# The last two passes of an expert's second layer, block by block, with a signal for each of the first blocks

### Which function is being tuned?

```python
x = x + attention(layernorm(x))                     # 4 x 1024 tokens, 512 wide
x_flat = layernorm(x).reshape(-1, 512)              # 4096 tokens
gates = softmax(x_flat @ gating_w)                  # 8 experts, the best 2 for each token
...                                                 # weights w_eff, at most 1280 rows for an expert
buf = buf.at[flat_e, pos_scatter].set(x_flat[flat_t], mode='drop')
h = jnp.maximum(jnp.einsum('ecd,edh->ech', buf, w1) + b1[:, None, :], 0.0)   # 512 -> 2048
out_e = jnp.einsum('ech,ehd->ecd', h, w2) + b2[:, None, :]                   # 2048 -> 512
out_flat = jnp.zeros_like(x_flat).at[flat_t].add(gathered * w_eff[:, None])
return x + out_flat
```

### Which lines change?

In the last step but one of a tile (step 16) TensorE now first turns half 2 of the next rows, and then runs passes 14 and 15 of the second layer together, block by block: both passes of block 0, both of block 1, and so on. Before, it ran pass 14, the turn, and pass 15, each pass over all blocks. Blocks 0 and 1 raise a new semaphore when they are complete, and VectorE's bias adds of these two wait for it; the others wait for the last product as before. POOL waits for each block's scaled rows, where it waited for those of all four. The number of matmuls is the same.

```diff
--- before.py
+++ after.py
@@ -311,7 +311,7 @@
         adds_done = n_("adds_done")
         et_full, et_split_hi, et_ready = n_("et_full"), n_("et_split_hi"), n_("et_ready")
         h_full, h32_done, h_split_hi, h_ready = n_("h_full"), n_("h32_done"), n_("h_split_hi"), n_("h_ready")
-        mm2_done = n_("mm2_done")
+        mm2_done, y_full = n_("mm2_done"), n_("y_full")
         y_read, y_done = n_("y_read"), n_("y_done")
         ctx.enter_context(pb)
 
@@ -508,9 +508,9 @@
 
             def add_rows(g):
 
-                pool.wait_ge(y_done, BT * (g + 1))
-                carry(pool)
                 for h in range(BT):
+                    pool.wait_ge(y_done, BT * g + h + 1)
+                    carry(pool)
                     nc.gpsimd.indirect_dma_start(
                         out=out, out_offset=bass.IndirectOffsetOnAxis(ap=tab_s[:, h, 0:1].bitcast(I32), axis=0),
                         in_=ys[:, h, :], in_offset=None, compute_op=ALU.add,
@@ -854,7 +854,10 @@
                 dve.wait_ge(b2_landed, 16 * (e + 1))
                 dve.wait_ge(adds_done, g + 1)
                 for h in range(BT):
-                    dve.wait_ge(mm2_done, MC * (g + 1) + 4)
+                    if h < 2:
+                        dve.wait_ge(y_full, 2 * g + h + 1)
+                    else:
+                        dve.wait_ge(mm2_done, MC * (g + 1) + 4)
                     ve_.tensor_tensor(ys[:, h, :], y_bank[h][:], b2_cur[:], ALU.add).then_inc(y_read, 1)
 
             def hidden(g, mm):
@@ -1331,6 +1334,12 @@
                 product(h_bank[s % 2][:, 0:P * blocks], lambda k: (w1_hi[:, k, cols], w1_lo[:, k, cols]),
                         lambda k: (et_hi[:, k, 0:P * blocks], et_lo[:, k, 0:P * blocks]), KC).then_inc(h_full, 1)
 
+            def block_product(n, h):
+
+                toks = slice(P * h, P * (h + 1))
+                return product(y_bank[h][:], lambda k: (h_hi[:, n % 4, toks], h_lo[:, n % 4, toks]),
+                               lambda k: (w2_hi[:, n, :], w2_lo[:, n, :]), 1, first=(n == 0), last=(n == MC - 1))
+
             def second_layer(e, g, n, blocks):
 
                 if n % 2 == 0:
@@ -1339,10 +1348,19 @@
                 if n == 0:
                     pe.wait_ge(y_read, BT * g + 1)
                 for h in range(blocks):
-                    toks = slice(P * h, P * (h + 1))
-                    ins = product(y_bank[h][:], lambda k: (h_hi[:, n % 4, toks], h_lo[:, n % 4, toks]),
-                                  lambda k: (w2_hi[:, n, :], w2_lo[:, n, :]), 1, first=(n == 0), last=(n == MC - 1))
+                    ins = block_product(n, h)
                 ins.then_inc(mm2_done, 1)
+
+            def second_layer_end(e, g, blocks):
+
+                pe.wait_ge(w2_ready, PAIRS * e + PAIRS)
+                pe.wait_ge(h_ready, MC * g + MC + 2)
+                for h in range(blocks):
+                    block_product(MC - 2, h)
+                    ins = block_product(MC - 1, h)
+                    if h < 2:
+                        ins.then_inc(y_full, 1)
+                ins.then_inc(mm2_done, 2)
 
             def tile(e, g, blocks):
                 for s in range(MC + LAG):
@@ -1350,10 +1368,11 @@
                         first_layer(e, g, s, blocks)
                     if s == TURN:
                         rows_turned(g + 1, 0)
-                    if s >= LAG:
+                    if LAG <= s < MC:
                         second_layer(e, g, s - LAG, blocks)
                     if s == MC:
                         rows_turned(g + 1, 2)
+                        second_layer_end(e, g, blocks)
 
             def counts(b):
 
@@ -1491,11 +1510,13 @@
                 if s == EARLY_NEXT:
                     pe.wait_ge(cum_read, B)
                     rows_turned(1, 0)
-                second_layer(0, 0, s - LAG, BT)
+                if s < MC:
+                    second_layer(0, 0, s - LAG, BT)
                 if s == 3:
                     counts(B - 1)
                 if s == MC:
                     rows_turned(1, 2)
+                    second_layer_end(0, 0, BT)
             pe.wait_ge(plan_ready, 1)
 
             with pe.Fori(0, E) as e:
```

### What did one profiled run look like?

One profiled execution on the slowest core, in us unless ns is written; L12 is line 12 of the kernel. 1 busy time (PEld: TensorE's weight loads), 2 busy tenths in 40 slices (PEclk: granted clock), 3 DMA queues, 4 the chain that ended last, 5 costly groups with the idle time before them and its releaser, 6 DMA issues.

```text
span 2087.2 us, 28714 instructions
## 1 busy us (share of the span) xinstructions
PE 2020.4 (97%) x10096; PEld 1750.4 (84%) x10097; DVE 931.5 (45%) x1766; ACT 597.7 (29%) x890; POOL 422.6 (20%) x472
## 2 busy tenths in 40 slices
PE   7999999997999999999999999999999999999996
PEld 6788888876779989998889888888998888888995
DVE  5455556566832463345233533342346235235332
ACT  3333333321321341234122422231224124124221
POOL 1012123335621211221121121120211111110221
PEclk9999999998999999999999999999999999999998
DMA  6212122154202440244022421330234124224221
GB/s 181 75 52 81 61 81 68 50 172 126 73 22 41 111 116 20 40 111 116 21 41 50 141 55 31 120 89 7 40 72 140 34 70 136 40 63 139 45 40 20
DMA packets 114878, 156.10 MB, mean 75 GB/s; under 512 B 28032, under 2 KB 60928, under 8 KB 114816
## 3 DMA queue, kind: packets, MB, share of 16 engines
q1 hardware_dynamic: 93216, 112.13, 16.9%
q0 software_dynamic: 21600, 43.16, 11.4%
HBM read 113.15 MB, written 42.10 MB: 74 GB/s over the span
## 4 chain that ended last, share of the span: by engine, by line
PE 90%; DVE 3%; issue 2%; ACT 1%; POOL 1%; DMA 1%; SPq 0%; ACTq 0%; DVEq 0%; POOLq 0%
PE bank L1287 28%; PE bank L1289 28%; PE bank L1288 28%; PE bank L1306 2%; PE bank L1295 2%; PE bank L1469 1%; PE bank L1457 1%; PE bank L1444 1%; POOL slot_table L528 0%; DMA xr<-_attn_hidden_states_dram 0%; DVE et_lo L850 0%; DVE w_lo L838 0%; ACT w_hi L629 0%; ACT h L659 0%; DMA xb<-_attn_hidden_states_dram 0%
## 5 line engine op out<-in xcount | busy, mean ns | idle before, releaser
L864 DVE CAST h_hi<-h 128x512 fp32r<-128x512 f32 x320 | 142.1, 444 | 841.1 <-ACT h L659 841.0
L659 ACT ACTIVATE h<-bank,b_cur 128x512 f32<-128x512 f32 x320 | 220.1, 688 | 993.9 <-PE bank L1289 993.7
L1287 PE MATMUL bank<-et_hi,w_hi 128*128 128x384 f32 (+1 forms) x1280 | 457.5, 357 | 12.6 <-issue 7.9
L1289 PE MATMUL bank<-et_hi,w_lo 128*128 128x384 f32 (+1 forms) x1280 | 456.3, 356 | 0.0
L1288 PE MATMUL bank<-et_lo,w_hi 128*128 128x384 f32 (+1 forms) x1280 | 455.0, 356 | 0.0
L1289 PE MATMUL bank<-w_hi,h_lo 128*128 128x512 f32 x1072 | 420.9, 393 | 0.0
L1287 PE MATMUL bank<-w_hi,h_hi 128*128 128x512 f32 x1072 | 420.6, 392 | 0.0
L1288 PE MATMUL bank<-w_lo,h_hi 128*128 128x512 f32 x1072 | 420.2, 392 | 0.0
L514 POOL DMA_INDIRECT out_dram<-ys,tab_s x80 | 132.8, 1660 | 1018.7 <-ACT ys L646 1000.4
L1287 PEld LDWEIGHTS bank<-et_hi,w_hi 128*128 128x128 f32 x1280 | 241.4, 189 | 42.7 <-issue 14.3
L1288 PEld LDWEIGHTS bank<-et_lo,w_hi 128*128 128x128 f32 x1280 | 241.3, 189 | 24.8
(11 more groups left out here) (186 smaller groups left out, 2214.8 us busy)
## 6 DMA issues: line engine op xcount, KB each, us to landing
w_raw<-L_ffn_w_dram SPq DMA_DIRECT2D x128, 512.0 KB, 3.4
xb<-_attn_hidden_states_dram SPq DMA_DIRECT2D x32, 256.0 KB, 2.7
xr<-_attn_hidden_states_dram SPq DMA_DIRECT2D x32, 256.0 KB, 3.3
out_dram<-x SPq DMA_DIRECT2D x32, 256.0 KB, 3.5
normed<-x1n SPq DMA_DIRECT2D x32, 256.0 KB, 3.5
normed<-zrow SPq DMA_DIRECT2D x1, 2048.0 KB, 8.2
out_dram<-zrow SPq DMA_DIRECT2D x1, 2048.0 KB, 13.3
b_cur<-L_ffn_b_dram SPq DMA_DIRECT2D x8, 256.0 KB, 3.0
```

The source lines that it names most:

```text
L659: nc.scalar.activation(h32[:, mm % 2, :], h_bank[mm % 2][:], ACT.Relu, bias=b1_cur[:, mm:mm + 1]) \
L864: ve_.tensor_copy(h_hi[:, mm % 4, :], h32[:, mm % 2, :]).then_inc(h_split_hi, 1)
L1287: mm_(out_, lh, rh, start=(first and c == 0), stop=False)
L1289: ins = mm_(out_, ll, rh, start=False, stop=(last and c == n - 1))
```

### How long did it take before?

| what | value |
|---|---|
| time, median of 3 runs | 2091.21 us (2087.82 to 2092.98) |
| the profiled execution's own time | 2088.93 us |
| its span | 2087.2 us |
| TensorE busy (PE) | 2020.4 us, 97% |
| VectorE busy (DVE) | 931.5 us, 45% |
| ScalarE busy (ACT) | 597.7 us, 29% |
| GpSimd busy (POOL) | 422.6 us, 20% |
| chain that ended last, share on PE | 90% |
| second-layer products (each of the three lines) | 1072, 392 to 393 ns each |
| mean granted TensorE clock | 0.991 |

### What was predicted before the run?

TensorE was taken to bound the experts, busy 97% of the span. Waits of 27.6 us at the turns, less 4.5, 1.2 and 1, gave +21 us: 2111 us, between 2099 and 2119, slower at 0.90.

### Faster or slower?

Change in run time: +0.72%.

| what | before | changed |
|---|---|---|
| time, median of 6 runs | 2089.44 us (2087.53 to 2092.98) | 2105.55 us (2103.41 to 2107.19) |
| span of the profiled execution | 2087.2 us | 2105.4 us |
| mean granted TensorE clock in it | 0.991 | 0.988 |

The ratio is 1.0072, with a 95% interval of 1.0062 to 1.0082: the change makes the kernel slower, by 15 us (0.0072 x 2089.44). The forecast was 2111 us, between 2099 and 2119.

A forecast was written before the change was run, and what follows sets the result against it.

The forecast's parts named there:

- The price of the wait in tiles that split no weights: At the turn, et_lo ends near 1602.1: 1.26 us lost in each of 7 three-block tiles, 0.58 in each of 5 four-block.
- The price in the tiles that do split weights: At the turn in an expert's last tile: 2.08 us lost in each of 6 three-block tiles, 1.70 with four blocks.
- this give-back: Starts of the next tile that waited for ScalarE behind the bias adds give back 1.2 us.
- all other gaps at changes of expert: TensorE's other gaps at expert changes, up to 3 us each, may absorb some delay; 1 us counted.
- That step of the forecast: The first tile splits weights too, so its turn was priced like an expert's last tile, among 2 four-block tiles at 1.70 us.
- The kernel's end: Behind the last matmul, with two blocks already away, two bias adds (1.3 us) and two issues (3.5) leave: about 4.5 us saved.
- 27.6 us of waits: Losses at the turns over all tiles: 6 x 2.08 + 2 x 1.70 + 7 x 1.26 + 5 x 0.58 us.
- 6.7 of savings: Set against the waits: 4.5 us at the kernel's end, 1.2 from waits for ScalarE, 1 from gaps at expert changes.

### Why the forecast of a slower kernel was right, and where its terms were off

**The cause.** Rows are worked in tiles of three or four blocks of 128 rows; an expert's last tile also splits weights of the next expert into high and low parts. Near a tile's end TensorE transposes the second half of the next tile's rows (the turn). TensorE runs the matmuls in the program's order, and the turn waits for VectorE's et_lo, the low part of the first half, which is ready 3.2 to 4.3 us behind the last product of the first layer. Before, two passes of the second layer stood between the two (4.2 us with three blocks); the change left one (2.1 us) and ran the other behind the turn. (A pass is one sixteenth of a layer's products for a tile.) The number of matmuls is the same, but TensorE now stands at each of the 20 turns (in the profile it is idle for 2.21 us from 1617.49 to 1619.70, with pass 14 behind the turn), 25.1 us in all where it was 1.1. Three runs show that this is the cause. With only this move made, and every pass, signal and wait as before, the kernel took 2111.85 us against 2090.0. With pass 14 put back ahead of the turn and the rest of the change kept it took 2086.39. With TensorE's changed order kept and et_lo made ahead of pass 15's hidden features it took 2080.07.

**The price of the wait in tiles that split no weights: right.** The forecast took pass 13's end and VectorE's row of work from one tile of the trace and moved them against each other: 1.26 us for each of 7 three-block tiles, 0.58 for each of 5 four-block tiles. Measured from turn to turn: 1.26 and 0.62 us on average.

**The price in the tiles that do split weights: 12.5 us forecast for the six of three blocks, 8.1 measured.** Each waits 2.03 us longer at the turn (2.21 for 0.18), as forecast. But the same later start of the next tile also pays for waits and gaps that stood behind it. In three of the six, before, its third pass waited for h from ScalarE, which was busy with the scaled rows; the trace of the kernel before has, in the tile with the turn at 968.76 us (975.97 in the changed kernel),

```profile
978.03 0.50 PE L1287 MATMUL bank<-et_hi,w_hi 128*128 128x512 f32 x1 [0.68 <-ACT h L659]
```

and that product starts 1.06 us behind the one before it, where 0.23 is usual: 0.83 us. The changed kernel has no such wait, and the tile grew by 1.06 us. The forecast had counted this give-back as 1.2 us for the whole kernel, from the three waits that the table of waits lists. The table leaves out smaller start gaps and the refill of TensorE behind each wait: the three tiles got back 1.0 us each (a pass of 2.08 us moved, less the growth without the clock, for which see below). In a fourth tile, with the turn at 760.13 us (763.19 in the changed kernel), the first product of the next tile waited for w_lo, the low part of the next expert's weights:

```profile
765.32 0.43 PE L1287 MATMUL bank<-et_hi,w_hi 128*128 128x384 f32 x1 [2.02 <-DVE w_lo L838]
```

That wait is gone too, and with it 2.0 us. The forecast had no term for waits for w_lo, 3.3 us in two places; it had 1 us for all other gaps at changes of expert. The fifth and sixth had gaps in which TensorE waited for nothing that the profile shows: 0.98 us at 1766.30, which is gone (1.3 us back, as the tile grew by 0.77 and not by 2.08), and the one at 1927.39, told below. In the one tile of four blocks that splits weights, 1.17 us was lost for 1.70 forecast: its wait for w_lo of 1.26 us became a gap of 0.58. With et_lo made early, where TensorE waits neither at the turn nor for h, the tile of the turn at 968.76 is 0.9 us shorter than before.

**Gaps at the start of loop code: forecast within that 1 us, larger.** Behind the first tile TensorE stood 4.01 us at the entry into the loops and stands 2.80 now; near the end of the kernel, at another such entry, it was 2.88 and is 1.65:

```profile
623.76 0.44 PE L1287 MATMUL bank<-et_hi,w_hi 128*128 128x384 f32 x1 [4.01 <-issue]
...
1927.39 0.44 PE L1287 MATMUL bank<-et_hi,w_hi 128*128 128x384 f32 x1 [2.88 <-issue]
```

```profile
625.57 0.44 PE L1290 MATMUL bank<-et_hi,w_hi 128*128 128x384 f32 x1 [2.80 <-issue]
...
1949.38 0.44 PE L1290 MATMUL bank<-et_hi,w_hi 128*128 128x384 f32 x1 [1.65 <-issue]
```

The first pair is of the kernel before, the second of the changed one. Both gaps took back 1.2 us, and the first tile got 0.5 us shorter, not 1.7 longer: its wait at the turn is 0.45 us, since VectorE has no w_lo there. That step of the forecast, which took the first tile for one that splits weights at its end, was wrong. Why the gaps shrank (what TensorE's sequencer waits for there) was not tried and stays open.

**The kernel's end: right in size.** Blocks 0 and 1 are signalled while block 2 is still in TensorE, so POOL's first add starts 0.4 us ahead of the last matmul's end and not 4.2 us behind it. The last add starts 5.24 us behind that end for 9.79: 4.55 us saved, 4.5 forecast. The forecast named 1.3 us of bias adds and 3.5 of issues, which add up to 4.8 and not to 4.5; that its figure met the 4.55 measured so closely is chance.

**Not in the forecast: the clock.** In three of the six tiles with a wait of 2.21 us TensorE ran at half speed right behind it. Busy time of each engine in three stretches around the turn at 1206.47 of the changed kernel (PE, PEld, DVE, ACT, POOL, then granted clock, DMA share, GB/s), then around the turn at 975.97, and behind the one at 763.19:

```profile
1203.90:1206.40 2.50, 0.35 (x2) 0.00 (x0) 2.50 (x4) 0.91 (x2) 0.00 (x0) 1.00 0.80 243
1206.50:1209.90 3.40, 3.40 (x13) 3.01 (x14) 1.38 (x2) 2.24 (x4) 0.00 (x0) 0.55 0.24 89
1210.50:1213.00 2.50, 2.50 (x13) 2.05 (x12) 2.50 (x4) 0.47 (x1) 0.00 (x0) 1.00 0.00 0
```

```profile
973.40:975.90 2.50, 0.35 (x2) 0.00 (x0) 2.50 (x4) 0.91 (x2) 0.00 (x0) 1.00 0.81 240
976.00:979.00 3.00, 3.00 (x18) 2.62 (x19) 1.29 (x2) 2.22 (x5) 0.00 (x0) 1.00 0.28 109
```

```profile
763.30:766.70 3.40, 3.40 (x13) 3.06 (x14) 1.38 (x2) 1.98 (x4) 0.00 (x0) 0.52 0.23 87
```

A granted 0.55 over 3.4 us is the 1.2 GHz level for nearly all of it; products there start 0.43 us apart for 0.23. The tile with that turn grew by 2.69 us where the one at 975.97, with the same wait and the full clock, grew by 1.06: 1.6 us more. The tiles with the turns at 1619.70 and 763.19 lost the same 1.6 us: from the start of the turn to the start of the eleventh product behind it pass 4.81, 4.84 and 4.86 us in these three tiles and 3.23 us in the three with the full clock. The tile at 763.19 grew by no more than 1.63 us because the wait of 2.02 us for w_lo was gone behind it. The Trainium skill, page "TensorE: Matmul & The Clock Gate", section "What's actually happening", says that the clock is 1.2 GHz by default and is let up to 2.4 GHz by how busy TensorE has lately been; by that rule, a wait can cost more than its own length, and this trace agrees. Its section on the measured gap of matmuls ("Wait — 56ns, not 53.3ns?") gives 426.7 ns from start to start for 512 columns at 1.2 GHz, beside the 0.43 us here. At the second of the two loop entries above the clock went the other way: behind the 2.88 us gap the kernel before ran at a granted 0.66 over 1927 to 1932 us, and behind the 1.65 us gap the changed one at 1.00 over 1949 to 1954, so that this tile got 0.77 us shorter in spite of its wait; from the first matmul behind the gap to the 81st pass 16.78 and 15.19 us, which is 1.6 us regained. Nor does a gap of that length fix the level: with pass 14 put back ahead of the turn the same gap was 2.87 us, and the granted clock over 1927.1 to 1932 was 1.00. The six timed runs of the changed kernel had mean granted clocks from 0.992 (2103.41 us) to 0.988 (2107.1 and 2107.19 us; the profiled one is the first of these). So the number of such stretches may differ from run to run, which no trace here shows.

**The sum, and the luck in it.** The forecast of +21 us stood for +20.7 - 4.55 = +16.1 us by the traces, or +15 by the ratio. It was 27.6 us of waits less 6.7 of savings. Of the 27.6, the first tile had 1.1 us too much for its wait. What the later start gave back, 2.2 us in the forecast (1.2 for h and 1 for gaps), was about 9.2 us: 3.0 in the three tiles that waited for h, 2.0 at the wait for w_lo, 1.3 and 1.2 at the gaps of the fifth and sixth tile, 1.2 behind the first tile, 0.5 in the tile of four blocks. The clock, which the forecast did not have, put back 3.2 us (three times 1.6 lost, once 1.6 regained). That gives 27.6 - 1.1 - 9.2 + 3.2 = 20.5 us, near the 20.7 measured. The direction and the main wait were forecast rightly. That the number came as near as it did is in part luck: the clock, which nobody had counted, covered 3.2 of the 7 us of give-back that were missed.

### What carries over to other kernels?

Work that stands ahead of a wait in an in-order queue is cover for that wait: before moving it behind, compare the time at which the awaited data are ready with the time at which the queue now arrives, for each kind of tile, and price the difference from one boundary in the timeline. Then look at the waits that follow in the next tile, for a later start pays for them too, and take their size from the distance of starts and not from the sum of listed waits. Where a block-wise finish is wanted, either leave a pass ahead of the wait (2086.39 us here) or make the awaited data earlier (2080.07 us, the fastest kernel measured).

### What did the runs show of the hardware that was not expected?

- The same wait of 2.21 us in the same code was followed by half the clock in three tiles and by the full clock in three. It was the same three tiles (the turns at 763.19, 1206.47 and 1619.70 us) in the changed kernel and, at 762.00, 1205.46 and 1618.77, in the one with only the turn moved. Each lost clock cost 1.6 us on top of the 2.21 us wait. A gap of 2.88 us at a loop entry was followed by a granted 0.66 over 5 us in the kernel before, and one of 2.87 us at the same place by 1.00 in the kernel with pass 14 put back.
- TensorE's gaps at the entry of loop code, 4.01 and 2.88 us, became 2.80 and 1.65 us when the code ahead of them was reordered; the number of matmuls was the same.
